# Forming the per-sample down and up weights on VectorE instead of GpSimd

### What does this kernel compute?

```python
dg = conditions @ down_gamma;  db = conditions @ down_beta
ug = conditions @ up_gamma;    ub = conditions @ up_beta
w_down = down_project[None] * dg[:, None, :] + db[:, None, :]
act    = relu(einsum('bsd,bdh->bsh', hidden_states, w_down))
w_up   = up_project[None] * ug[:, None, :] + ub[:, None, :]
x      = x + (einsum('bsh,bhd->bsd', act, w_up) + hidden_states)
# then x += a decoded per-sample linear layer
#      x += attention over the 16 heads inside each token, with modulated weights
#      x += an MLP over six normalised or shifted copies of x (norms with gathered gains)
```

### What does the change do?

The four operations for chunks 1 to 7 leave GpSimd's program and enter VectorE's with the same operands, waits and signals. In a step they stand behind the product that writes hnT (the gated product of the second norm, L1574) and ahead of the one that writes hid (L1582). There the up weights of chunk n are formed and then the down weights of chunk n+1; in step 0 the down weights of chunk 1 alone are formed, behind squares(). On GpSimd nothing takes their place.

```diff
--- before.py
+++ after.py
@@ -487,38 +487,12 @@
                     gp.tensor_tensor(q, q, neghalf[:, 0:4 * CB].rearrange("p (l a b) -> p l a b", l=2, a=2), ALU.pow
                                      ).then_inc(gs_dem, 1)
 
-            def sample_down(c):
-
-                after(gp, d_dgb, c - 1, 16)
-                after(gp, p_down, c - 1)
-                settled(gp)
-                gp.tensor_tensor(w_down[:, :, :].rearrange("p k (b h) -> p k b h", h=H0),
-                                 down_proj[:, :, :].unsqueeze(2).to_broadcast([128, 2, CB, H0]), by_sample(down_gb[:, 0, :]),
-                                 ALU.mult).then_inc(w_da, 1)
-                after(gp, w_da, c)
-                gp.tensor_tensor(w_down[:, :, :].rearrange("p k (b h) -> p k b h", h=H0),
-                                 w_down[:, :, :].rearrange("p k (b h) -> p k b h", h=H0), by_sample(down_gb[:, 1, :]),
-                                 ALU.add).then_inc(w_d, 1)
-
-            def sample_up(c):
-
-                after(gp, d_ugb, c - 1, 32)
-                settled(gp)
-                gp.tensor_tensor(w_up.rearrange("p (b d) -> p b d", d=D), w_up.rearrange("p (b d) -> p b d", d=D),
-                                 up_proj[:, :].unsqueeze(1).to_broadcast([128, CB // 2, D]), ALU.mult).then_inc(w_ua, 1)
-                after(gp, w_ua, c)
-                gp.tensor_tensor(w_up, w_up, up_gb[:, 1, :], ALU.add).then_inc(w_u, 1)
-
-            sample_down(1)
-            sample_up(1)
             gp.wait_ge(vs_ss, 1)
             demodulation(0, 4)
             networks()
             demodulation(4, NC)
 
             def step(n, a, v, d, e):
-                if a is not None and a == 1:
-                    sample_down(2)
                 if d is not None:
                     if first(d):
                         gp.wait_ge(vs_mv, 1)
@@ -547,8 +521,6 @@
                     gp.tensor_scalar(onehot[0:24, :], idx_rows[:, :], rowclass[0:24, :], None, ALU.is_equal).then_inc(g_oh, 1)
                     gp.indirect_dma_start(pwgb[:, 0, :], None, t["pw_gb"],
                                           bass.IndirectOffsetOnAxis(ap=pw_now[:, 0:1], axis=0)).then_inc(d_pw[0], 16)
-                    if a is not None:
-                        sample_up(a)
                     after(gp, d_or, d, 16)
                     gp.tensor_tensor(by_batch2(attnT[:, :, :]), by_batch2(attnT[:, :, :]), per_batch2(style[:, 1, :, :], d),
                                      ALU.mult).then_inc(g_ao, 1)
@@ -566,8 +538,6 @@
                 if e is not None:
                     after(gp, v_yr, e, 4)
                     gp.dma_start(out[:, e * NT:e * NT + NT, :], yn[:, :, :]).then_inc(d_out, 16)
-                if a is not None and 1 < a < NC - 1:
-                    sample_down(a + 1)
                 if d is not None:
                     after(gp, v_mv[0], d, 4)
                     settled(gp)
@@ -1436,6 +1406,28 @@
                     ve_.wait_ge(vs_last_u, 4)
                 ins.then_inc(vs_u, 1)
 
+            def sample_down(c):
+
+                after(ve_, d_dgb, c - 1, 16)
+                after(ve_, p_down, c - 1)
+                settled(ve_)
+                tt(w_down[:, :, :].rearrange("p k (b h) -> p k b h", h=H0),
+                                 down_proj[:, :, :].unsqueeze(2).to_broadcast([128, 2, CB, H0]), by_sample(down_gb[:, 0, :]),
+                                 ALU.mult).then_inc(w_da, 1)
+                after(ve_, w_da, c)
+                tt(w_down[:, :, :].rearrange("p k (b h) -> p k b h", h=H0),
+                                 w_down[:, :, :].rearrange("p k (b h) -> p k b h", h=H0), by_sample(down_gb[:, 1, :]),
+                                 ALU.add).then_inc(w_d, 1)
+
+            def sample_up(c):
+
+                after(ve_, d_ugb, c - 1, 32)
+                settled(ve_)
+                tt(w_up.rearrange("p (b d) -> p b d", d=D), w_up.rearrange("p (b d) -> p b d", d=D),
+                                 up_proj[:, :].unsqueeze(1).to_broadcast([128, CB // 2, D]), ALU.mult).then_inc(w_ua, 1)
+                after(ve_, w_ua, c)
+                tt(w_up, w_up, up_gb[:, 1, :], ALU.add).then_inc(w_u, 1)
+
             def squares():
                 ve_.wait_ge(s_load, LAYERS)
                 tt(sq[:, 0, :, :], kwT[:, :, :], kwT[:, :, :], ALU.mult)
@@ -1576,6 +1568,11 @@
                     first_factor(0)
                     first_factor(1)
                     squares()
+                    sample_down(1)
+                if a is not None and a > 0:
+                    sample_up(a)
+                    if a < NC - 1:
+                        sample_down(a + 1)
                 if e is not None:
                     after(ve_, a_th, e)
                     after(ve_, p_y, e - 1)
```

### What did one profiled run look like?

The page is one execution under the profiler, slowest core; times in us unless marked ns, Lnnn a source line. Parts: engine busy times, 40 slices in busy tenths (PEclk is TensorE's granted clock), DMA queues, the critical chain, the costliest instruction groups (busy, mean ns, idle before and its releaser), DMA issues.

```text
span 551.7 us, 10164 instructions
## 1 busy us (share of the span) xinstructions
PE 433.8 (79%) x4158; PEld 274.1 (50%) x4158; DVE 329.3 (60%) x613; ACT 281.5 (51%) x424; POOL 238.9 (43%) x172
## 2 busy tenths in 40 slices
PE   6695645912489997999799789969998989849981
PEld 4692344512355555556455556546565556424541
DVE  2265535593048287828873876497658859464833
ACT  1100389253455776387639754775679486402010
POOL 3039999240052644265345525462523232152221
PEclk9798768966589997999899989999999999979897
DMA  7669532530854834493447535652633282211011
GB/s 262 208 128 338 147 105 45 137 96 18 214 139 118 242 97 122 120 267 94 143 123 219 153 109 152 166 154 81 181 88 120 78 229 81 74 63 55 1 39 38
DMA packets 72996, 72.29 MB, mean 131 GB/s; under 512 B 54263, under 2 KB 56245, under 8 KB 72565
## 3 DMA queue, kind: packets, MB, share of 16 engines
q1 hardware_dynamic: 68660, 55.10, 37.3%
q0 software_dynamic: 3712, 12.59, 6.9%
q10 hardware_dynamic: 576, 3.95, 1.8%
HBM read 50.25 MB, written 21.23 MB: 130 GB/s over the span
## 4 chain that ended last, share of the span: by engine, by line
PE 47%; DVE 15%; issue 12%; ACT 12%; DMA 6%; POOL 3%; SPq 3%; POOLq 0%; DVEq 0%; ACTq 0%
PE ph L833 10%; PE pk L812 6%; ACT bd L1185 6%; PE ph L842 6%; PE ph L795 4%; DVE x2T L1626 4%; PE pp L851 3%; PE pp L795 3%; PE pk L833 3%; ACT kc L1179 2%; DMA cols<-in_cols 2%; SPq L332 2%; PE pp L970 2%; DMA last_gb<-in_last_gb 2%; PE pp L826 1%
## 5 line engine op out<-in xcount | busy, mean ns | idle before, releaser
L1198 ACT ACTIVATE bd<-vc,ownrow 128x512 f32<-128x512 f32 x124 | 78.5, 717 | 0.0
L1185 ACT ACTIVATE bd<-kc,ownrow 128x512 f32<-128x512 f32 x120 | 75.8, 710 | 0.3
L812 PE MATMUL pk<-bd,kc 128*32 128x128 f32 x1024 | 35.3, 297 | 17.6 <-ACT bd L1185 17.6
L487 POOL TENSOR_TENSOR demod<-demod,neghalf 128x32 f32<-128x32 f32 x8 | 44.8, 5620 | 0.0
L812 PEld LDWEIGHTS pk<-bd,kc 128*32 128x32 f32 x1024 | 30.3, 120 | 28.3 <-ACT bd L1185 22.1
L812 PE MATMUL pk<-bd,et 128*32 128x128 f32 x1024 | 34.4, 291 | 3.4 <-ACT bd L1198 3.4
L553 POOL TENSOR_TENSOR attnT<-attnT,style 128x1024 f32<-128x1024 f32 x6 | 11.4, 1902 | 54.5 <-DMA attnT<-av_dram 54.5
L842 PE MATMUL ph<-w,hid 128*128 128x256 f32 x128 | 34.2, 413 | 0.0
L812 PEld LDWEIGHTS pk<-bd,et 128*32 128x32 f32 x1024 | 30.3, 119 | 7.5 <-issue 6.8
L795 PE MATMUL pp<-xT,kwT 128*128 128x512 f32 x64 | 30.7, 625 | 3.2 <-DVE xT L1652 3.2
L795 PE MATMUL ph<-attnT,owT 128*128 128x512 f32 x48 | 24.0, 646 | 8.1 <-POOL attnT L553 4.3
(11 more groups left out here) (320 smaller groups left out, 965.3 us busy)
## 6 DMA issues: line engine op xcount, KB each, us to landing
up_gb<-up_dram SPq DMA_DIRECT2D x14, 512.0 KB, 6.7
xin<-in_x SPq DMA_DIRECT2D x8, 512.0 KB, 5.4
x_dram<-x SPq DMA_DIRECT2D x8, 512.0 KB, 2.7
k_dram<-kx SPq DMA_DIRECT2D x16, 256.0 KB, 3.5
kt<-k_dram SPq DMA_DIRECT2D x8, 512.0 KB
v_dram<-kx SPq DMA_DIRECT2D x8, 512.0 KB
vt<-v_dram SPq DMA_DIRECT2D x8, 512.0 KB, 6.1
x1r<-x_dram SPq DMA_DIRECT2D x8, 512.0 KB, 3.7
```

What stands on the lines that cost most here:

```text
L487: gp.tensor_tensor(q, q, neghalf[:, 0:4 * CB].rearrange("p (l a b) -> p l a b", l=2, a=2), ALU.pow).then_inc(gs_dem, 1)
L812: ins = mm(pk[32 * r:32 * r + 32, o:o + 128], weights(h, 4 * i + r)[:, 16 * pair:16 * pair + 32], bd[:, h, 8 * i + 2 * r + pair, :], start ...
L1185: fn(bd[:, h, :, 16 * b:16 * b + 16].rearrange("p (q z) x -> p q z x", z=2), kc[:, 16 * h:16 * h + 16, :].rearrange("p q (z x) -> p q z x" ...
L1198: fn(bd[:, h, :, 16 * b:16 * b + 16], vc[:, SH * h:SH * h + SH, :], ACT.Copy, scale=ownrow[:, 1, b:b + 1]).then_inc(s, 1)
```

### What were the times without the change?

| what | value |
|---|---|
| median of 3 runs | 553.47 us (553.0 to 553.56) |
| the profiled execution | 553.47 us, span 551.7 us, granted TensorE clock 0.902 |
| TensorE (PE) matmul busy | 433.8 us, 79% of the span |
| VectorE (DVE) busy | 329.3 us, 60% |
| ScalarE (ACT) busy | 281.5 us, 51% |
| GpSimd (POOL) busy | 238.9 us, 43% |
| L1626 on VectorE (x2T, two halves) in steps 2 to 7 | 20.9 us in 12 instructions, 746 to 2830 ns each |
| L1504 on VectorE, one row of 256 (x2k) | 2.44 us at 114.64, 0.41 us at 122.12 |
| one of GpSimd's four forming operations (L495, L499, L507, L510) | medians of 2.37 to 2.69 us |

### What was expected?

TensorE was taken to set the pace in the steady steps, waiting mainly for x2T. Gains of 12.4 us (x2T) and about 4 us (tables), together 16.4, gave about 537 us; about 1 us given back made 538, range 534 to 545.

### Did it help?

Change in run time: -4.0%.

| what | before | after |
|---|---|---|
| ratio of the times, 95% interval | 1 | 0.9602 (0.9571 to 0.9633) |
| the profiled execution, us | 553.47 | 530.75 |
| its span, us | 551.7 | 529.0 |
| its granted TensorE clock | 0.902 | 0.907 |
| GpSimd busy, us | 238.9 | 171.0 |

The kernel is 4.0% faster.

What follows compares the result with a forecast made beforehand.

Steps and rivals of the forecast that it cites:

- The prediction's rival: Steps 3 to 6: x2T slow for another reason, forming at 2.4 us overflows VectorE's gap; about 567 us, chance of slower 0.04.
- the two engines getting in each other's way: x2T in steps 3 to 6: GpSimd's down-weight forming slows VectorE; taking it away returns 4 x 3.1 = 12.4 us.
- a lower granted clock: Allowance on the whole time: with new small waits, a lower granted clock gives back about 1 us.
- two subtractions of this splitting: Small tables, end of step 1: 2.46 and 2.44 us beside GpSimd's up weights, 0.42 and 0.41 without; about 4 us gained.
- the gap of 7.00 us: VectorE's wait for ScalarE's tanh: four added operations take 4.9 us a step, 2.1 us remain, hid is not delayed.

### Why was the prediction wrong in size and right in direction?

**The main cause.** In steps 3 to 6 of the kernel before, GpSimd formed the next chunk's down weights while VectorE computed x2T, the attention layer's output that TensorE next has to turn (transpose). VectorE's two halves took 4.52 us there and 1.41 without it. TensorE stood idle 3.99 us instead of 0.88, and then ran its next matmuls at half clock. Taking the overlap away gave back 12.4 us of waits and 7.2 us of slow matmuls, 19.6 of the 22.7 us between the two profiled executions. This is shown: with the forming left on GpSimd and the down weights of these steps only moved in time, to where VectorE waits for ScalarE's tanh, the stretch behind the setup (from TensorE's attention scores of step 2 to its last matmuls) became 19.84 us shorter than before, against 20.46 with the change. The prediction's rival, that x2T was slow for another reason, falls with the same run: each half of x2T took 744 to 753 ns there.

**x2T.** The prediction read the slow x2T as the two engines getting in each other's way and counted four steps of 3.1 us. Measured: 3.10, 3.11, 3.09 and 3.09 us. The timeline of VectorE before shows how, as the second half of x2T:

```profile
263.11 2.83 DVE L1626 SCALAR_TENSOR_TENSOR x2T<-tT,cols,x1r 128x512 f32<-128x512 f32 x1
```

GpSimd's addition, which also reads two tensors in SBUF, ran from 262.70 to 265.38; this half ended at 265.94, 0.56 us behind it, where a free half takes 0.75 us in all. In the other three steps it ended 0.55 or 0.56 us behind the addition too. So the half seems not to have run more slowly but to have stood until GpSimd was done. The Trainium skill, page "SBUF — State Buffer", section "SBUF: two separate sides", says that VectorE and GpSimd share one pair of ports as an exclusive lock, held for a whole instruction, which a VectorE operation with two SBUF inputs needs while GpSimd reads SBUF. The trace agrees: a subtraction over a single partition row of 256 elements took 2.44 us beside GpSimd and 0.41 us alone, so the wait goes by GpSimd's instruction and not by the size of VectorE's.

**The clock: the step that failed.** The prediction said "I give back about 1 us for new small waits and a lower granted clock". The clock went the other way and gave 7.2 us. In the kernel before, each idle stretch of 4.0 us on TensorE brought a granted clock of 0.50, which is 1.2 GHz, and the matmuls behind it paid 1.4 to 2.7 us a step until it was 1.00 again. In steps 3, 4 and 6 the clock fell inside the wait; in step 5 it was 1.00 through the wait and the turn of x2T (1.09 us), and fell only then. In the changed kernel, with the wait 0.9 us long, the matmuls behind it took 4.0 us in each of these steps, and the clock read in step 4 was 1.00. Two runs show that the wait does this and not GpSimd. With x2T delayed by four more operations on VectorE and no forming on GpSimd, waits of 4.0 us and the clock of 0.50 came back, and the kernel took 552.4 us on average. With TensorE given other matmuls through the old wait, x2T as slow as ever, the clock stayed at 1.00 and the stretch behind the setup became 7.9 us shorter, 7.2 of it in the matmuls behind the waits. The Trainium skill, page "TensorE: Matmul & The Clock Gate", section "Part 1: The HAM clock gate (the "warmup" mystery)", says that the array's clock has two levels and falls to the lower when the engine has been idle; the trace agrees, with 0.50 and 1.00 as the levels. The prediction priced the wait by its length alone; the slow matmuls behind it belonged to the price too, and in the profile before they were there to be seen: the turn of x2T took 1.97 us behind the long wait and 1.09 us in step 2 behind a short one.

**The tables.** At the end of step 1 VectorE splits small tables into bf16 parts, and TensorE then waits for the DMA that brings them back. The prediction counted 4 us for two subtractions of this splitting, which ran beside GpSimd's up weights. The subtractions fell from 2.46 and 2.44 us to 0.42 and 0.41, and TensorE's wait for the tables from 13.83 to 9.59 us. With the up weights alone put back on GpSimd that wait was 13.7 us again, and 13.80 where the down weights were only moved in time. Of the 4.25 us, 1.7 reached the end: the setup ahead of the tables ran 2.5 us later in the profiled execution. Part of that is one group of 12 matmuls, which took 3.20 us instead of 1.83. Whether the change brings the delay stays open. The run of the changed kernel with x2T delayed, whose setup is the same, had this group at 3.19 us. But the run with the down weights moved in time on GpSimd, whose setup is that of the kernel before, had it at 1.83 us and still reached step 2 4.3 us later than the kernel before.

**The cost on VectorE.** The prediction put four operations of 1.22 us into the gap of 7.00 us in which VectorE waits for ScalarE's tanh, and left 2.1 us of it. In step 4 they took 1.22 to 1.23 us each, and 2.16 us were left.

The sum was therefore 12.4 + 4 - 1 for x2T, tables and clock. Measured were 12.4 of waits, 7.2 of slow matmuls and 4.25 at the tables, less 2.5 in the setup, and 1.4 in small parts that no run takes apart. The time of 530.69 to 533.04 us lies below the forecast 538 and just outside its range of 534 to 545; without the loss in the setup it would have lain further outside.

### What carries over to other kernels?

When an elementwise operation on VectorE takes several times its usual time, look at what GpSimd does in the same microseconds; here, moving GpSimd's work in time was worth 19.84 us behind the setup, and moving it to the faster engine 20.46. And price a wait of TensorE by the wait and by the matmuls behind it, from a place in the same trace where the same group follows a short wait.

### What did the runs show that was not expected?

In the kernel before, a wait of 4.0 us on TensorE instead of 0.9 cost up to 5.8 us: 3.1 us more of wait and, in step 3, 2.71 us more for the matmuls behind it at half clock. With other TensorE work in its place, the same 4 us cost nothing behind it. GpSimd's own operations hardly suffered from the overlap: its addition took 2.68 us beside x2T and 2.39 us when it was moved away, 0.3 us against the 3.1 us that VectorE lost.
